# Attention of a product-key memory layer on four quarters of the array, with its queries in the banks of the similarities

## What was changed

- **Quarters.** `values_and_logits` puts the mask first, then alternates two matmuls of the logits with two of the values for each tile. The values are no longer 64 by 128 (8 matmuls) but 64 by 64 (16), on the lower array rows. In odd tiles they are written to the other half of the partitions (`half(i ^ (t % 2))`), so the two images of such a tile stand swapped in `values`. `probs_transposed` uses all four quarters likewise: even tiles as before, odd tiles crosswise into the second bank of `side`; `attend` takes both from there and writes row half 0 and 64 to banks chosen by `t % 2`.
- **Queries.** `queries(u)` moves from behind chunk 15 to right behind the raw scores at chunk 1 and writes into `sims`. It waits until VectorE has sorted the lists out of `sims` (`sims_free`), and `similarities` of a later unit waits for its copy (`q_ready`). `qT` is doubled.
- **Times.** Raw scores behind chunk 1 (2 before) and their copy behind pair 3 (4); copy of the queries behind pair 4 (12); rows at chunk 11 (12); transposes at chunk 18 (19); `probsT` behind pair 13 (14); all sorting steps one pair sooner.
- **Loads.** At a unit boundary tile_b 0 and 1 are issued before the wait for the thresholds and before tile_a.

```diff
-J_RAW, J_SIMS, J_LOGITS, J_ROWS, J_Q, J_PROBST, J_ATTEND = 2, 5, 8, 12, 15, 19, 22
-A_RAW, A_V, A_PROBS, A_ROWS_OUT, A_OVER, A_Q, A_PROBST = 4, 8, 9, 10, 11, 12, 14
+J_RAW, J_SIMS, J_LOGITS, J_ROWS, J_PROBST, J_ATTEND = 1, 5, 8, 11, 18, 22
+A_RAW, A_Q, A_V, A_PROBS, A_ROWS_OUT, A_OVER, A_PROBST = 3, 4, 8, 9, 10, 10, 13
-SELECT_AT = [9 + 16 * n // SELECT_STEPS for n in range(SELECT_STEPS)]
+SELECT_AT = [8 + 16 * n // SELECT_STEPS for n in range(SELECT_STEPS)]
...
+        def half(i):
+
+            return slice(i * SEQ, (i + 1) * SEQ)
...
                 def first_loads(u):
 
+                    load_b(u, 0)
+                    load_b(u, 1)
                     sp.wait_ge(q["thr_added"], 16 * (u + 1))
                     load_a(u, 0)
                     load_a(u, 1)
-                    load_b(u, 0)
-                    load_b(u, 1)
                     load_a(u, 2)
...
                         pe.wait_ge(q["sims_free"], v)
+                    if v > 1:
+                        pe.wait_ge(q["q_ready"], v - 1)
...
                 def queries(v):
 
-                    if v > 0:
-                        pe.wait_ge(q["v_ready"], v)
-                    pe.wait_ge(q["rows_ready"], v + 2)
+                    pe.wait_ge(q["sims_free"], min(v + 2, UNITS))
...
-                            last = mm(side[0:D, cc], wq_all[:, part, wq], hT[:, columns(v)][:, cc],
+                            last = mm(sims[0:D].rearrange("p t k -> p (t k)")[:, cc], wq_all[:, part, wq], hT[:, columns(v)][:, cc],
...
-                    for t in range(TILES):
-                        tt = slice(t * P, (t + 1) * P)
-                        last = mm(side[:, HALF + t * D:HALF + (t + 1) * D], accS[D:P, tt], wo[D:P, w // NBLK, :],
-                                  start=True, stop=True)
-                    last.then_inc(q["v_ps"], 1)
                     mm(side[:, 0:HALF], ident_r[:], causal[:].rearrange("p t k -> p (t k)"),
                        start=True, stop=False)
                     for t in range(TILES):
+                        at = [slice((2 * t + i) * SEQ, (2 * t + i + 1) * SEQ) for i in range(2)]
                         for i in range(2):
-                            at = slice((2 * t + i) * SEQ, (2 * t + i + 1) * SEQ)
-                            last = mm(side[i * SEQ:(i + 1) * SEQ, t * SEQ:(t + 1) * SEQ],
-                                      qT[:, at], accS[0:D, at], start=False, stop=t == TILES - 1)
-                    last.then_inc(q["logits_ps"], 1)
+                            last = mm(side[half(i), t * SEQ:(t + 1) * SEQ],
+                                      qT[:, w % 2, at[i]], accS[0:D, at[i]], start=False, stop=t == TILES - 1)
+                        if t == TILES - 1:
+                            last.then_inc(q["logits_ps"], 1)
+                        for i in range(2):
+                            last = mm(side[half(i ^ (t % 2)), HALF + t * D:HALF + (t + 1) * D],
+                                      accS[D:P, at[i]], wo[D:P, w // NBLK, :], start=True, stop=True)
+                    last.then_inc(q["v_ps"], 1)
 
                 def probs_transposed(w):
                     pe.wait_ge(q["probs_ready"], w + 1)
-                    if w + 2 <= UNITS:
-                        pe.wait_ge(q["q_ready"], w + 2)
+                    pe.wait_ge(q["v_ready"], w + 1)
+                    pe.wait_ge(q["rows_ready"], min(w + 3, UNITS + 1))
                     for t in range(TILES):
+                        at = (t % 2) * HALF + (t // 2) * SEQ
                         for i in range(2):
-                            hp = slice(i * SEQ, (i + 1) * SEQ)
-                            last = mm(side[hp, t * SEQ:(t + 1) * SEQ], probs[hp, t, :], ident[hp, hp],
-                                      start=True, stop=True)
+                            last = mm(side[half(i ^ (t % 2)), at:at + SEQ], probs[half(i), t, :],
+                                      ident[half(i), half(i)], start=True, stop=True)
...
                         for i in range(2):
-                            hp = slice(i * SEQ, (i + 1) * SEQ)
-                            last = mm(side[hp, t * P:t * P + D + 1], probsT[hp, t, :], values[hp, t, :],
+                            keys = half(i ^ (t % 2))
+                            last = mm(side[half(i), at:at + D + 1], probsT[keys, t % 2, jj], values[keys, t, :],
                                       start=True, stop=True)
...
                 def copy_queries(v):
                     act.wait_ge(q["q_ps"], v + 1)
+                    if v > 1:
+                        act.wait_ge(q["logits_ps"], v - 1)
```

More of the change, by code:

```diff
@@ L605, in memory @@
         tok_rows = sb("tok_rows", [2 * TILES, P])
-        qT = sb("qT", [D, BLK])
+        qT = sb("qT", [D, 2, BLK])
         sT = sb("sT", [P, BLK])
@@ L620, in memory @@
         top1 = sb("top1", [P, TILES])
-        probsT = sb("probsT", [P, TILES, SEQ])
-        rsum = sb("rsum", [P, TILES])
+        probsT = sb("probsT", [P, 2, HALF // 2])
+        rsum = sb("rsum", [P, TILES // 2, 2])
         y = sb("y", [P, TILES, D])
+        def half(i):
+            return slice(i * SEQ, (i + 1) * SEQ)
         def pair(d):
@@ L757, in raw_scores @@
                     elif v == 3:
-                        pe.wait_ge(q["q_ready"], 1)
+                        pe.wait_ge(q["rows_ready"], 2)
                     elif v == 2:
@@ L843, in attend @@
                     pe.wait_ge(q["probsT_ready"], w + 1)
-                    pe.wait_ge(q["v_ready"], w + 1)
                     if w == 0:
@@ L847, in attend @@
                     for t in range(TILES):
+                        at = ((t % 2) * TILES // 2 + t // 2) * P
+                        jj = slice((t // 2) * SEQ, (t // 2 + 1) * SEQ)
                         for i in range(2):
-                            hp = slice(i * SEQ, (i + 1) * SEQ)
-                            last = mm(side[hp, t * P:t * P + D + 1], probsT[hp, t, :], values[hp, t, :],
+                            keys = half(i ^ (t % 2))
+                            last = mm(side[half(i), at:at + D + 1], probsT[keys, t % 2, jj], values[keys, t, :],
                                       start=True, stop=True)
@@ L880, in _ @@
                             raw_scores(u + 2)
+                        if g == J_RAW:
+                            queries(u)
                         if g == J_SIMS and u + 2 < UNITS:
@@ L886, in _ @@
                             token_rows(u + 1)
-                        if g == J_Q:
-                            queries(u)
                         if g == J_PROBST and u > 0:
@@ L920, in copy_queries @@
                     act.wait_ge(q["q_ps"], v + 1)
-                    a.activation(qT[:], side[0:D, :], ACT.Copy, scale=float(D) ** -0.5).then_inc(q["q_ready"], 1)
+                    if v > 1:
+                        act.wait_ge(q["logits_ps"], v - 1)
+                    a.activation(qT[:, v % 2], sims[0:D].rearrange("p t k -> p (t k)"), ACT.Copy,
+                                 scale=float(D) ** -0.5).then_inc(q["q_ready"], 1)
                 def copy_values(w):
@@ L937, in copy_probsT @@
                         act.wait_ge(q["y_ps"], w)
-                    a.copy(probsT[:].rearrange("p t k -> p (t k)"), side[:, 0:HALF]).then_inc(q["probsT_ready"], 1)
+                    a.copy(probsT[:], side[:].rearrange("p (a k) -> p a k", a=2)[:, :, 0:HALF // 2]
+                           ).then_inc(q["probsT_ready"], 1)
                 def bend(k):
@@ L963, in _ @@
                             copy_scores(u + 2)
+                        if d == A_Q:
+                            copy_queries(u)
                         if d == A_V and u > 0:
@@ L971, in _ @@
                             exp_over(u + 1)
-                        if d == A_Q:
-                            copy_queries(u)
                         if d == A_PROBST and u > 0:
@@ L1084, in output @@
                         dve.wait_ge(q["y_added"], w)
-                    tiles = side[:].rearrange("p (t k) -> p t k", t=TILES)
-                    s.did(v_.reciprocal(rsum[:], tiles[:, :, D]))
+                    tiles = side[:].rearrange("p (a t k) -> p t a k", a=2, t=TILES // 2)
+                    s.did(v_.reciprocal(rsum[:], tiles[:, :, :, D]))
                     s.settle()
-                    v_.tensor_tensor(y[:], tiles[:, :, 0:D], spread(rsum[:], 2, D), ALU.mult
-                                     ).then_inc(q["y_ready"], 1)
+                    v_.tensor_tensor(y[:].rearrange("p (t a) k -> p t a k", a=2), tiles[:, :, :, 0:D],
+                                     spread(rsum[:], 3, D), ALU.mult).then_inc(q["y_ready"], 1)
                 s.did(v_.memset(pack[:], 0.0))
```

## The computation

```python
q = (x @ Wq).reshape(b, n, HEADS, DIM) * DIM ** (-0.5)
sim = einsum('pbnhd,pkhd->pbnhk', queries_pk, pk_keys)   # 2 halves x 64 keys
scores, idx = top_k(sim, 16)                             # of each half
final_scores, pk_idx = top_k(all 256 sums, 16)           # then softmax
k = einsum('bnhk,bnhkd->bnhd', kv_scores, keys_table[ind])
v = einsum('bnhk,bnhkd->bnhd', kv_scores, values_table[ind])
attn = softmax(where(causal, einsum('bihd,bjhd->bhij', q, k), neg))
out = einsum('bhij,bjhd->bhid', attn, v) ... @ Wo
```

## The kernel as it stood

| | us |
|---|---|
| median of 3 runs | 5268.41 |
| lowest and highest run | 5267.93, 5271.81 |
| the profiled execution | 5258.59 |
| its span | 5256.8 |
| PE, DVE, ACT busy in the span | 4770.2, 4582.3, 4272.1 |

### Profiler output for the unedited kernel

One profiled execution on the slowest core, in us unless ns is written; L12 is line 12 of the kernel. 1 busy time (PEld: TensorE's weight loads), 2 busy tenths in 40 slices (PEclk: granted clock), 3 DMA queues, 4 the chain that ended last, 5 costly groups with the idle time before them and its releaser, 6 DMA issues. The chain is left out here.

```text
span 5256.8 us, 60807 instructions
## 1 busy us (share of the span) xinstructions
PE 4770.2 (91%) x20293; PEld 2569.8 (49%) x20293; DVE 4582.3 (87%) x12294; ACT 4272.1 (81%) x2922; POOL 369.0 (7%) x224
## 2 busy tenths in 40 slices
PE   4459999999999999999999999999999999324998
PEld 3324444444444444444444444444444444223997
DVE  5589999999999999999999999999999996575677
ACT  2259999999999999999999999999999999112453
POOL 0000000000000000000000000000000000111010
PEclk9999999999999999999999999999999999555999
DMA  5244445444544454445445545554455443000000
GB/s 140 58 123 119 117 120 136 118 117 119 133 117 117 121 129 117 117 121 129 117 117 125 126 117 125 129 128 120 119 128 128 118 116 80 2 0 13 5 5 9
DMA packets 183949, 537.73 MB, mean 102 GB/s; under 512 B 20002, under 2 KB 54131, under 8 KB 182483
## 3 DMA queue, kind: packets, MB, share of 16 engines
q1 hardware_dynamic: 178514, 517.06, 38.6%
q0 software_dynamic: 5120, 16.78, 2.1%
HBM read 497.59 MB, written 69.74 MB: 108 GB/s over the span
## 5 line engine op out<-in xcount | busy, mean ns | idle before, releaser
L866 PE MATMUL acc<-weight,table 128*128 128x512 f32 x8192 | 3636.7, 599 | 27.4 <-ACT weight L949 27.4
L995 DVE TENSOR_TENSOR weight<-tile_a,tile_b 128x2048 f32<-128x2048 f32 x1024 | 2338.1, 2284 | 226.6 <-DMA tile_b<-sT_all 181.0
L866 PEld LDWEIGHTS acc<-weight,table 128*128 128x128 f32 x8192 | 1542.8, 191 | 1845.1 <-issue 1772.4
L943 ACT ACTIVATE weight<-weight 128x2048 f32<-128x2048 f32 x1024 | 1952.4, 1907 | 175.9 <-DVE weight L995 171.8
L949 ACT ACTIVATE weight<-weight 128x2048 f32<-128x2048 f32 x1024 | 1942.1, 1897 | 0.0
L1592 ACT ACTIVATE hidden<-ps_h,b1e 128x512 f32<-128x512 f32 x256 | 170.1, 687 | 184.9 <-PE ps_h L1511 184.8
L746 POOL TENSOR_TENSOR H<-H,y 128x512 f32<-128x512 f32 x64 | 202.2, 3160 | 1545.8 <-DVE y L1088 1545.8
L1537 PEld LDWEIGHTS ps_e<-w,hidden 128*128 128x128 f32 x2048 | 257.8, 192 | 13.8 <-ACT hidden L1592 0.9
L1537 PE MATMUL ps_e<-w,hidden 128*128 128x64 f32 x2048 | 259.3, 273 | 0.4 <-ACT hidden L1592 0.4
L141 ACT ACTIVATE norm_std<-norm_sumsq,eps 128x8 f32<-128x8 f32 x40 | 12.1, 301 | 266.6 <-DVE norm_sumsq L138 266.4
L735 POOL DMA_DIRECT2D sT_all<-rows_all x64 | 50.2, 784 | 2420.0 <-DMA rows_all<-tok_rows 2420.0
(11 more groups left out here) (205 smaller groups left out, 3687.2 us busy)
## 6 DMA issues: line engine op xcount, KB each, us to landing
tile_a<-sT_all SPq DMA_DIRECT2D x512, 512.0 KB, 4.7
tile_b<-sT_all SPq DMA_DIRECT2D x256, 512.0 KB, 9.4
sT_all<-sT SPq DMA_DIRECT2D x64, 512.0 KB, 2.6
rdenB<-rows_all SPq DMA_DIRECT2D x64, 512.0 KB, 12.4
table_sorted<-in_table SPq DMA_DIRECT2D x16, 1024.0 KB, 11.2
table<-table_sorted SPq DMA_DIRECT2D x32, 512.0 KB, 4.6
sT_all<-rows_all POOLq DMA_DIRECT2D x64, 256.0 KB, 4.0
X<-in_x SPq DMA_DIRECT2D x8, 1024.0 KB, 4.7
```

The lines of the kernel that those rows point to most:

```text
L866: last = mm(acc[u % 2][:, cc], table[:, jp, i, low, :], weight[k % RING][:, low, cc], start=c == 0, stop=c == CHUNKS - 1)
L943: a.activation(weight[k % RING][:], weight[k % RING][:], ACT.Prelu, alpha=STEEP).then_inc(q["bent"], 1)
L995: v_.tensor_tensor(weight[k % RING][:], spread(tile_a[i % A_RING][:], 1, 2), tile_b[:, 2 * jp:2 * jp + 2], ALU.add).then_inc(q["sum_dve"], 1)
```

## On the chip

Faster: a run takes 2.2% less time than it did.

The median is 5154.87 us (4 runs, 5147.40 to 5163.71) against 5269.51 us for the kernel before: a ratio of 0.9783, with a 95% interval of 0.9766 to 0.9800. The forecast was 5138, the range 5090 to 5215.

The account below looks back on a forecast made before the run. Three engines within 5 us per unit; afterwards VectorE with its loads paces at 62.6 us: (64.6 - 62.6) x 63 = 126, plus 4 behind the last unit, 5258.6 - 130 = 5128.6, plus 9.8 to the median: 5138 us, range 5090 to 5215.

Parts of the forecast that it names:

- What bounds the kernel: Layer loop: TensorE, ScalarE, VectorE busy 64.2, 61.7, 59.9 us of 64.6 per unit; the next takes over after some 3.
- both prices: Per unit: TensorE from 63.96 us down 2.9 to 61.1; VectorE with its loads from 64.6 to 62.6.
- Quarters: TensorE's small matmuls: four quarters at once save 1.9 us at values and logits, 0.5 each at transposes and attention.
- Rival 1: TensorE's small matmuls: two quarters at a time remain the limit, 63.1 us per unit, 5184 us in all; chance 0.22.
- Queries and score copy: TensorE's moved queries and ScalarE's copy of raw scores a pair sooner: both priced at 0.
- rival 4: ScalarE held at the score copy 3.2 us in every unit: slower, 5283 us; chance 0.06.
- Loads: Unit boundary: tile_b first cuts addition 0's wait from 3.30 to 0.4 us; VectorE's unit shrinks by 0.9 to 2.4.
- the 10 us that the prediction carried over from before: Whole kernel: the median of the runs lies 9.8 us above the profiled execution, taking 5128.6 to 5138.
- The step behind the last unit: Behind the last unit: three groups of small matmuls, running alone at half clock, save 4 us together.
- The sorting steps: VectorE: a pair sooner, they move 1.4 us of candidate sums ahead of addition 2's wait, worth up to 0.5 more.
- Thresholds a pair sooner: Threshold rows: only a wider margin, the rows leaving at ScalarE's pair 10 as before; 0.
- The half clock: TensorE's stretches at 1.2 instead of 2.4 GHz vanish, the small matmuls being 1.5 us long instead of 3.4.

Follow-up runs that it names:

- Experiment 1: The kernel before with only the four-quarter matmuls (values, transposes, attention), order, places and loads unchanged: 5255.50 us, ratio 0.9977.
- experiment 2: The kernel before with only tile_b 0 and 1 issued ahead of the thresholds' wait and tile_a: 5260.60 us, ratio 0.9987.
- experiment 3: The changed kernel with the matmuls, the copy of probsT and the output step as before the change: 5249.59 us, ratio to before 0.9965.
- experiment 4: The changed kernel with the order of loads of before: 5224.79 us, ratio to before 0.9920.
- experiment 8: The changed kernel with the sorting steps back where they were (SELECT_AT from 9 instead of 8): 5183.41 us, ratio to before 0.9829.
- experiment 7: The changed kernel with softmax step at pair 8, rows copied at ScalarE's pair 9, tile_a 0 ahead of tile_b 0 and 1: 5045.60 us, ratio to before 0.9574.
- experiment 10: The kernel of experiment 7 with the two-quarter matmuls of before: 5245.95 us, ratio to before 0.9950.
- Experiment 5: The changed kernel with VectorE's softmax step (V_LOGITS) at pair 8 instead of 9: 5146.36 us, ratio to before 0.9766.

## Afterwards

### Why the prediction was right, and where not

*What bounds the kernel.* Right: two paces within one microsecond, shown by experiments 1 to 4 from both sides. This step carried the forecast. (That the halves were all of the change was too simple: the rest is worth 31 us beside the quarters and 11 beside the loads.) An addition of both prices (2.9 and 2 us per unit) would have given 5269.5 - 63 x 4.9 = 4961.

*Quarters.* Taken at 1.5 us for the stretch and 0.54 for each of the others; 1.4 and 0.62 measured. TensorE's unit without waits is 61.1 us in the unit shown, as forecast. Rival 1, two quarters at a time, is excluded by 64 passes in 1.10 us. The Trainium skill, "TensorE: Matmul & The Clock Gate", section on packing small matmuls, lists that a weight load overlaps a running matmul only where the row groups differ; ahead of that list it also lets a load go ahead into the background weight buffer. The trace disagrees with the narrower rule: pairs in the same rows took 1.08 us and pairs in different rows 1.07, and four quarters took no longer for twice the passes.

*Queries and score copy.* Priced at nothing, and nothing they cost: ScalarE waits 9.2 us for the raw scores in 3000 us, so rival 4 did not come about. Even in experiment 3, with 2.5 us of that wait in each unit, the unit stays at TensorE's own pace.

*Loads.* Right in kind, mis-sized at the point taken. The prediction let addition 0 wait 0.4 us and addition 2 up to 1.9, gave VectorE's unit 62 to 63.3 us and took 62.6. Measured are 0.56 and 1.23 us on the mean, and a unit of 62.9. These 0.3 us x 63 = 20 us are more than the whole miss of 17. Some luck is in the rest. The profiled execution took 5153.1 us where the sum had 5128.6, 24.5 too long: 20 by the unit and 5 outside the layer (its part ahead 5 us shorter, the mixture of experts 10 us longer, which nothing in the change touches). But it lay 2 us below the median, and not the 10 us that the prediction carried over from before, and that gave 8 back. The step behind the last unit held: 4 us forecast, 4.7 measured.

The sorting steps were given up to 0.5 us of this, and experiment 8 measures 0.46, but at addition 0 and not, as the prediction had it, at addition 2.

*Thresholds a pair sooner.* The step said 0, the rows leaving at ScalarE's pair 10 as before. They do, and the thresholds land on the mean 0.3 us behind the end of addition 13, where they had landed 0.5 us ahead of it. That is harmless in this order, since tile_a 0 leaves only 1.3 us behind that end. What the prediction did not see is that more time lay here: with the rows sooner and tile_a 0 first, both together, experiment 7 gains 109 us.

*The half clock.* The cause was right and the forecast wrong. The prediction let these stretches vanish because the small matmuls had become short. Experiment 1 agrees, where the quarters alone leave 2 of 17, and so does experiment 10, where the long stretch of small matmuls brings 23 of them with TensorE nowhere idle. In the changed kernel 14 are there all the same, for another reason: TensorE reaches the threshold rows before VectorE has read the logits out of the same banks, and each of the 14 begins within 1.3 us of a wait there of 2 us or more. `token_rows` had waited on `logits_ready` before, too, at no cost; the change put the rows one chunk sooner (`J_ROWS` 12 to 11) and left `V_LOGITS` at 9, and the prediction looked at the new waits alone. Experiment 5 takes away the wait, and the stretches go with it. They cost little, since they fall into TensorE's spare time.

### What to carry to other kernels

Where two engines pace a loop within a per cent, price each half of a change against the other's pace, and try both halves alone and undone: alone they gave 12 and 7 us here, and the whole change 115. When a reader waits for late transfers, look at what each of them is bound to; the one bound to nothing recent should be made ready early and then put first, and both are needed (101 us with both, 7 by the sooner rows alone, 33 lost by the order alone).

### What the runs showed of the hardware

Four 64 by 64 tiles of the array ran fp32 passes at the same time: 64 passes in 1.10 us against 32 in 1.08 on two tiles, and 32 passes in 0.62 us on four.

GpSimd's addition into `H` (128 by 512, the same instruction in all kernels) takes 3.2 us before and 1.3 after, and VectorE's addition that overlaps it then up to 3.1 instead of 2.28. GpSimd in order of time, before and after:

```profile
2459.01 3.26 POOL L746 TENSOR_TENSOR H<-H,y 128x512 f32<-128x512 f32 x1 [24.16 <-DVE y L1088]
```

```profile
2085.59 1.27 POOL L750 TENSOR_TENSOR H<-H,y 128x512 f32<-128x512 f32 x1 [22.17 <-DVE y L1097]
```

Before, it came up 0.16 us after an addition of VectorE had begun (2458.85), and its 3.26 us outlast that; after, addition 2 waits for its tile, GpSimd starts first (2085.59), and the addition behind it (2086.17) is the one that is longer. Whichever came first ran at its own pace and the other stood. Between 1000 and 4000 us VectorE came first in all 46 cases before; after, GpSimd came first in 32 of 48 and had the time to itself in the other 16. The Trainium skill, "SBUF — State Buffer", section on the two separate sides of SBUF, says that a VectorE instruction with two SBUF inputs and one of GpSimd that reads SBUF exclude each other for the whole instruction; the traces agree, with 1.3 and 3.2 us for one and the same instruction.

The granted clock fell to 0.50 behind TensorE's new wait of 2.0 to 3.3 us in 14 units of the changed kernel, and in none of experiment 5, where that wait was gone and others of up to 1.6 us stood at the attention. It fell as well with no wait at all, 23 times in experiment 10, each time right behind the small matmuls on two quarters.
